# Grouped-query attention stage: output projection starts in the first of four steps, and VectorE splits Q/K before its copy of transposed probabilities

### What does this kernel compute?

```python
def _gqa_forward(hidden_state, encoder_hidden_state, encoder_attention_mask, ...):
    # NH = 32 query heads of HD = 16, KVH = 8 key heads, GROUPS = 4
    q = hidden_state @ Wq + bq
    k = encoder_hidden_state @ Wk + bk
    v = encoder_hidden_state @ Wv + bv
...
    scores = jnp.einsum('bkgld,bksd->bkgls', q, k) * scale
    scores = scores + encoder_attention_mask[:, :, None, :, :]
    attn = jax.nn.softmax(scores, axis=-1)
    out = jnp.einsum('bkgls,bksd->bkgld', attn, v)
    out = out.transpose(0, 3, 1, 2, 4).reshape(b, l, H)
    out = out @ Wo + bo
    x = out + hidden_state
    mu = jnp.mean(x, axis=-1, keepdims=True)
    var = jnp.var(x, axis=-1, keepdims=True)
    return (x - mu) * jax.lax.rsqrt(var + EPS) * gamma + beta
```

### What was edited?

With `GQA`, the 12 matmuls of the output projection of token tile 0 are spread over six pairs, two in each (the last two pairs of step 0 and the four of step 1), where they were three in each of the four pairs of step 1. Tile 1 stays with three in each pair of step 2. On VectorE, with `GQA`, `low_qk` in the last pair of each step stands ahead of the copy of the transposed probabilities and not behind it. The other two attention stages keep their order.

```diff
--- before.py
+++ after.py
@@ -600,13 +600,15 @@
                     sa = back_step(vf, vb, g, 2)
                     sp_ = back_step(vf, vb, g, 3)
                     for p in range(NPAIR):
+                        if GQA and F and p == NPAIR - 1:
+                            low_qk(vf, g)
                         if sp_ is not None:
 
                             n = unit(sp_[0], sp_[1], 2 * p + 1)
                             dve.wait_ge(sem["pe_pt"], n + 1)
                             nc.vector.tensor_copy(PTb[:, sp_[1] % 2, 1, 2 * p:2 * p + 2, :],
                                                   ps[:, B_PT + 1, :].rearrange("p (h s) -> p h s", h=2)).then_inc(sem["dve_pt"], 1)
-                        if F and p == NPAIR - 1:
+                        if F and p == NPAIR - 1 and not GQA:
                             low_qk(vf, g)
                         if O and g == 0 and p == 0:
                             low(v, u, "y", yT)
@@ -753,6 +755,7 @@
                     last.then_inc(sem["pe_T"], 1)
 
             NM = len(PAIRS) * KC
+            O_SLOTS = [(0, 2), (0, 3), (1, 0), (1, 1), (1, 2), (1, 3), (2, 0), (2, 1), (2, 2), (2, 3)]
 
             def token_product(kind, t, aT, w, width, part=range(NM)):
 
@@ -872,7 +875,15 @@
                                     last = nc.tensor.matmul(ps[:, B_A + t, hh * S:(hh + 1) * S], lhsT, rhs, start=True, stop=True)
                                 last.then_inc(sem["pe_a"], 1)
                         part = range(p * NM // NPAIR, (p + 1) * NM // NPAIR)
-                        if O and g in (1, 2):
+                        if O and GQA and (g, p) in O_SLOTS:
+                            t, slots = g // 2, [q for q in O_SLOTS if q[0] // 2 == g // 2]
+                            i = slots.index((g, p))
+                            if i == 0:
+
+                                pe.wait_ge(sem["dve_T"], item_no(v, u, ("y", t)) + 1)
+                                bank_free(v, u, ("O", t))
+                            token_product("O", t, yT, wo, D, range(i * NM // len(slots), (i + 1) * NM // len(slots)))
+                        if O and not GQA and g in (1, 2):
 
                             if p == 0:
 
```

### What does the profiler show before the change?

How to read it: one execution, slowest core, us unless ns; L and a number is a source line. 1 busy time by engine, 2 the same in 40 slices (tenths; PEclk the granted TensorE clock), 3 DMA queues, 4 the chain that set the end, 5 groups by cost and what they waited for, 6 DMA issues and landing times. The chain is left out here.

```text
span 1937.9 us, 34883 instructions
## 1 busy us (share of the span) xinstructions
PE 1737.8 (90%) x11889; PEld 1414.0 (73%) x11889; DVE 1059.4 (55%) x2932; ACT 959.2 (49%) x2488; POOL 281.9 (15%) x248
## 2 busy tenths in 40 slices
PE   4999999848999999699985899999999489999997
PEld 3777778737888888569975677777776377888885
DVE  5666666544422321124434778888786366666654
ACT  3656555625222222122324777777776156655653
POOL 3111112021312211000001001110111411111100
PEclk9999999978999999899995999999998699999999
DMA  6545555433110110313226333434332355555552
GB/s 205 160 144 163 162 166 166 131 115 130 44 66 12 53 44 1 114 38 127 97 79 173 93 95 103 111 77 97 93 89 45 132 183 159 163 167 153 163 148 82
DMA packets 129183, 220.20 MB, mean 114 GB/s; under 512 B 12397, under 2 KB 47690, under 8 KB 129098
## 3 DMA queue, kind: packets, MB, share of 16 engines
q1 hardware_dynamic: 129098, 219.09, 37.7%
HBM read 153.96 MB, written 65.08 MB: 113 GB/s over the span
## 5 line engine op out<-in xcount | busy, mean ns | idle before, releaser
L505 ACT ACTIVATE l_Pb<-ps,l_negmax 128x256 f32<-128x256 f32 x512 | 235.6, 473 | 204.8 <-DVE l_negmax L630 204.8
L607 DVE COPY l_PTb<-ps 128x512 f32<-128x512 f32 x256 | 176.3, 689 | 274.1 <-PE ps L843 273.8
L843 PEld LDWEIGHTS ps<-ident,l_Pb 128*128 128x128 f32 x2048 | 223.1, 142 | 104.5 <-issue 90.6
L843 PE MATMUL ps<-ident,l_Pb 128*128 128x128 f32 x2048 | 283.3, 282 | 1.3 <-ACT l_PTb L490 1.3
L502 ACT ACTIVATE l_Pb<-l_Pb,l_negmax 128x256 f32<-128x256 f32 x512 | 218.5, 497 | 94.3 <-DVE l_negmax L625 93.8
L793 PE MATMUL ps<-l_xT,l_wq 128*128 128x256 f32 x1152 | 216.3, 309 | 20.1 <-DVE l_E L682 6.1
L793 PEld LDWEIGHTS ps<-l_xT,l_wq 128*128 128x128 f32 x1152 | 166.9, 198 | 33.6 <-DVE l_E L682 12.7
L625 DVE CUSTOM_DVE_ANT_0 l_Pb<-ps,l_maskN 128x256 f32<-128x256 f32 x512 | 187.1, 420 | 1.0 <-issue 0.9
L1158 PE MATMUL ps<-mlp_w,mlp_gT 128*128 128x512 f32 x768 | 185.8, 391 | 0.0
L1144 PE MATMUL ps<-mlp_xT,mlp_w 128*128 128x512 f32 x768 | 184.5, 392 | 1.4 <-DVE mlp_xT L1088 1.4
L490 ACT ACTIVATE l_PTb<-ps 128x512 f32<-128x512 f32 x256 | 151.5, 592 | 60.2 <-PE ps L843 58.1
(11 more groups left out here) (167 smaller groups left out, 2408.8 us busy)
## 6 DMA issues: line engine op xcount, KB each, us to landing
split<-l_E SPq DMA_DIRECT2D x64, 512.0 KB, 2.6
l_st<-split SPq DMA_DIRECT2D x128, 256.0 KB
l_cin<-in_ctx SPq DMA_DIRECT2D x32, 512.0 KB, 5.1
l_st<-split SPq DMA_DIRECT2D x128, 128.0 KB
hidden<-l_xo SPq DMA_DIRECT2D x24, 512.0 KB, 3.1
l_xin<-hidden SPq DMA_DIRECT2D x24, 512.0 KB, 4.1
l_xres<-hidden SPq DMA_DIRECT2D x24, 512.0 KB, 4.7
l_qst<-split SPq DMA_DIRECT2D x96, 128.0 KB
```

The costliest lines, as they stand in the source:

```text
L505: last = nc.scalar.activation(Pb[:, t, h], ps[:, B_A + t, (h % 2) * S:(h % 2 + 1) * S], ACT.Exp, bias=negmax[:, t, h:h + 1], accum_out=sum ...
L607: nc.vector.tensor_copy(PTb[:, sp_[1] % 2, 1, 2 * p:2 * p + 2, :], ps[:, B_PT + 1, :].rearrange("p (h s) -> p h s", h=2)).then_inc(sem["dv ...
L843: last = nc.tensor.transpose(ps[:, B_PT + kt, hh * S + t * P:hh * S + (t + 1) * P], Pb[:, t, 2 * p + hh, kt * P:(kt + 1) * P], ident[:])
```

### What were the times without the change?

| what | value |
|---|---|
| time, median of 3 (range) | 1937.88 us (1937.35 to 1939.92) |
| profiled execution, its own time | 1939.85 us |
| its span | 1937.9 us |
| PE busy | 1737.8 us (90%) |
| DVE busy | 1059.4 us (55%) |
| ACT busy | 959.2 us (49%) |
| granted TensorE clock, mean | 0.957 |

### Faster or slower?

The kernel now needs 0.61% more time.

| | median (range), us | ratio to before, 95% interval |
|---|---|---|
| before, timed beside it | 1939.84 (1937.35 to 1943.62) | |
| changed | 1951.85 (1949.74 to 1953.89) | 1.0061 [1.0048, 1.0074] |

The changed kernel is slower by about 12 us, and the time lies outside the forecast range of 1934 to 1945 us. The span of the profiled execution went from 1937.9 to 1949.7 us. The same number of instructions ran; the copy of the mask, once a batch, shows where the time went: from the first of them to the last there were 395.1 us before (1044.6 to 1439.7) and 406.9 us after (1046.7 to 1453.6), 11.8 us more. That is also what the span grew by: 2.1 us more ahead of the first copy and 2.1 us less behind the last cancel in it.

The account below looks back on a forecast made before the run. TensorE was taken to set the pace in the grouped-query stage. The terms 4.8 + 2.1 - 5.7 gave about +1.2 us, plus 0.8 us for a thinner step 1: from 1937.9 to 1939.9 us, range 1934 to 1945.

Parts of the forecast that it names:

- TensorE sets the pace and idles only in few places: Grouped-query stage: TensorE matmuls stand back to back, idling 1.13 us at step 0's end and at batch end, 0.33 for V.
- The end of step 0 has room for the moved matmuls: End of step 0: four output matmuls, 0.95 us, run inside TensorE's 1.13 us wait for ScalarE's late copy.
- Step 1 gives back the whole 0.95 us: Step 1: shorter by up to 0.95 us a batch, 5.7 us in the six iterations that have all parts.
- The later copy makes the head outputs wait 0.3 us after step 0: End of step 0: VectorE's copy ends after the split, about 0.3 us new wait, +2.1 us in seven iterations.
- V comes 0.6 us later at the end of a batch: End of step 3: copy moves behind the split, mask work and V about 0.6 us later, +4.8 us in eight batches.
- An idle time costs what it lasts: Unwritten assumption throughout the sum: waits enter by length alone, such as +0.6 us for V in each batch.
- The start of the stage: First batches of the stage: no term of their own, counted among eight batches at +0.6 us each for later V.

### Why was the prediction wrong?

The main cause of the measured 12 us: in the last step of a batch VectorE's split of Q/K, which makes their low part, cannot start before ScalarE has made the high part, so putting it ahead of the copy of transposed probabilities only moves that copy, and all of VectorE's work behind it, about 0.6 us later. TensorE waits for V there; its wait grew from 0.33 to 0.90 us, and its clock then fell to half speed after four of five steady batch ends, which the forecast had not priced. With the old order back in this one step the kernel took 1940.1 us against 1939.3 us before (ratio 1.0000 [0.9989, 1.0010]); with the new order in this one step alone it took 1950.3 us against 1942.0 us (ratio 1.0049).

Point by point:

- *TensorE sets the pace and idles only in few places.* Right. A steady batch of 56.6 us had 53.9 us of PE, and its waits stood at the end of step 0 (1.13 us) and at the end of the batch (0.66, 0.33 and 0.57 us).
- *The end of step 0 has room for the moved matmuls.* Right: the wait of 1.13 us fell to 0.21 us, and step 0 took 15.01 us against 15.00 us with four matmuls more.
- *Step 1 gives back the whole 0.95 us.* Oversized. With the matmuls moved alone a batch took 56.1 us against 56.6 us, so 0.5 us. In the changed kernel step 1 itself waits 0.21 us for ScalarE's copy of the head outputs, and step 2 took 13.10 us against 12.92 us. So part of TensorE's gain goes into waits; that VectorE is what holds it in step 2 is inferred, not shown. With the matmuls moved alone the kernel took 1936.6 us against 1939.3 us, ratio 0.9987 [0.9974, 1.0000].
- *The later copy makes the head outputs wait 0.3 us after step 0.* Right, 0.24 us. As a whole the new order in steps 0 to 2 cost about 0.5 us a batch: 56.6 us with it and 56.1 us without it, the matmuls moved and the old order in step 3 in both.
- *V comes 0.6 us later at the end of a batch.* Right in place and size: 0.90 against 0.33 us of wait, and step 3 took 16.38 us against 15.78 us.
- *An idle time costs what it lasts.* This was the failed step, and it was never written down: the sum priced each wait by its length alone. Behind the longer V wait the granted clock fell to its lower level of 1.2 GHz for some 3.5 us. In the same execution a batch with the fall took 58.5 us and one without 57.1 us: 1.4 us, more than twice the 0.57 us by which the wait had grown. The four such batches make 5.3 us, the largest part of the loss. With six idle transposes put into the V wait, and V as late as without them, the steady batches took 57.0 or 57.1 us at full clock, and the kernel 1943.0 us against 1939.3 us (ratio 1.0009 [0.9999, 1.0019]). That is inside the forecast range of 1934 to 1945 us, but it is not the order of work alone: 1.3 us of the gain is a fall in the second stretch that the kernel before had too. Without the four falls alone the changed kernel would stand at about 1946.5 us (an estimate: 1951.85 - 5.3), so the two mis-sized terms, step 1 and the start of the stage, count as well.
- *The start of the stage* was priced like a steady batch, at one longer wait. The stretch between the first two mask copies took 58.3 us against 54.8 us. Its V wait was 1.10 us against 0.50 us, and behind it the clock was low for about 7 us, which the kernel before lacks there. From the transposes of `cin` to the next mask copy it took 30.5 us (1074.5 to 1105.0) against 27.8 us (1071.6 to 1099.4); with VectorE's order changed alone, where the clock stayed at 1.00 there, 28.3 us. So about 2.2 us of the 3.5 us are the clock (an estimate from these differences). This too goes with the order in step 3: the stretch took 57.9 us with the new order in step 3 alone, and 55.2 us with the old order back in it. The variant with the six transposes has none at that place and kept the fall (58.2 us), which is most of what it still loses.

What stays open: what decides at which batch ends the clock falls. The V wait was 0.9 us at every steady batch end where step 3 had the new order and no transposes filled the wait; the fall came after four of five steady batches in the changed kernel, after five of five with the new order in step 3 alone, and after one of five with VectorE's order changed alone, each in one profiled execution. The kernel before had one fall in the stage's second stretch behind waits of 0.47, 0.51 and 0.49 us, and none in its steady batches behind 0.66, 0.33 and 0.57 us. So neither the V wait nor the sum of the three by itself tells whether the clock falls; what the runs show is that in steady batches it fell only with the longer V wait, and not once where transposes filled that wait.

The Trainium skill, in the page "TensorE: Matmul & The Clock Gate", section "A second HAM failure mode: psum-queue depth-cycling", tells of a kernel whose matmul engine "micro-idles between MM groups frequently enough" that its clock goes down and up, so that throughput suffers while a matmul at full clock looks as it should. By that rule, the traces here agree: three idles of 0.69, 0.90 and 0.57 us stand within 5 us ahead of the fall, and the same row of eight transposes takes 1.94 us after it and 1.09 us without it. The same page, in "What's actually happening", has a table of two states, 1.2 and 2.4 GHz; the traces here agree: in windows of 0.5 us through the fall (1302 to 1309 us) the clock was 0.50 or 1.00 wherever a window did not cross a change.

### What carries over to other kernels?

Before an instruction is put ahead of another on an in-order engine, see in the trace what it waits for: if its input comes later than the other's, the swap only moves the other one back. Where the matmul engine has several short waits close together, a longer one among them can cost more than its length, so look at the granted clock by batch and not only at busy shares, and price a wait there with and without a fall. Read the stretches at the start of a stage too: here the kernel before showed one such fall there. Matmuls moved into a wait gain only as far as the other engines let the step they left become shorter: 0.5 us of 0.95 us here.

### What did the hardware show unexpectedly?

A wait that grew by 0.57 us, no single idle in the steady batches above 0.93 us, was followed by half clock for about 3.5 us, and this repeated in four of five steady batches. Useless work cured it there: six transposes, 0.82 us of TensorE time per batch, made the stage 6.8 us shorter than the same kernel without them.
